# Layer 1's feed-forward, the norm after it and layer 2 put into one block, with the norm taken apart and spread over both

### Which function is being tuned?

```python
# layer 1: the second half of its sum
xn = _layernorm(x, axis=-1)
gate = jnp.einsum('bsd,hd->bsh', xn, wg)          # 128 -> 384, weights int32 / 127
up = jnp.einsum('bsd,hd->bsh', xn, wu)
x += jnp.einsum('bsh,dh->bsd', silu(gate) * up, wd)
# layer 2
xn = _layernorm(x, axis=-1)
# windowed attention: each token attends to itself and to the two tokens before it, 16 heads of 8
q, k, v = xn @ Wq.T + bq, xn @ Wk.T + bk, xn @ Wv.T + bv
att = softmax over j in (0, 1, 2) of (q * shift(k, j)).sum(per head) * scale
y = sum_j att_j * shift(v, j);  x += y @ Wo.T + bo
# feed-forward of the same xn: 128 -> 512 -> 512 -> 512 -> 128
h = silu(xn @ w1.T * s1) * (xn @ w2.T * s2)
h = gelu(h @ h1.T * hs1);  h = gelu(h @ h2.T * hs2);  x += h @ w3.T * s3
```

### What does the change do?

The three blocks become one. `norm` is replaced by a class `Norm` whose pieces the other programs call. In `ffn1` the loop has one turn less, and four places `after(0)` to `after(3)` in the order of the last chunks take the norm's pieces: aggregates and root of the first 16 tiles, their reciprocals and the normalization of chunk 0, its turn on TensorE ahead of the last `down` with its high and low part, and root and reciprocals of the other 16 tiles. In layer 2 each chunk but the last normalizes the next one: VectorE behind the low parts `pj_lo`, TensorE behind the head sums into bank 4, ScalarE behind the copy of the first head sum and VectorE behind the differences. Layer 2's loop has three turns, and the last two chunks are written out. GpSimd clears the old semaphores at the head of the one block, and adds the bias to a chunk only when its z is made. The weight parts get a semaphore that TensorE waits for. The diff, cut to its core (layer 2's programs are for the most part only moved to another indentation):

```diff
-def norm(k, tag, xh, xl):
...
-def ffn1(k, later):
+def ffn1(k, later, norm, st):
...
+    def passes(engine, gated, down, after):
+
+        gated((0, 0), (0, 1))
+        last = NCH // 2 - 1
+        with engine.Fori(0, last - 1) as j:
+            gated((j, 1), (j + 1, 0))
+            down((j, 0))
+            gated((j + 1, 0), (j + 1, 1))
+            down((j, 1))
+        gated((last - 1, 1), (last, 0))
+        after(0)
+        down((last - 1, 0))
+        gated((last, 0), (last, 1))
+        down((last - 1, 1))
+        after(1)
+        gated((last, 1), None)
+        down((last, 0))
+        after(2)
+        down((last, 1))
+        after(3)
...
+    def pe_program(pe):
...
+        def after(place):
+            if place == 2:
+                pe.wait_ge(sg_ready, (NCH - 1) * KT1 + 1)
+                norm.turn(pe, 0, 0, 0)
...
+    def act_program(act):
...
+        def after(place):
+            if place == 0:
+                norm.deviation(act, 0)
+            elif place == 2:
+                norm.high_part(act, 0, 0)
+            elif place == 3:
+                norm.deviation(act, 1)
...
+    def dve_program(dve):
...
+            if isinstance(i, int):
+                aggregate(i * TPC, TPC)
+
+        def aggregate(first, tiles):
+            dve.wait_ge(stats_done, first + tiles)
+            for t in range(first, first + tiles):
+                dve.bn_aggr(k.mv[:, t, :], k.st[:, t, :]).then_inc(norm.aggregated, 1)
+
+        def after(place):
+            if place == 0:
+                aggregate(0, TILES // 2)
+            elif place == 1:
+                norm.reciprocals(dve, 0)
+                norm.normalize(dve, 0, 0)
+            elif place == 2:
+                norm.low_part(dve, 0, 0)
+            elif place == 3:
+                norm.reciprocals(dve, 1)
...
+class Norm:
...
+    def deviation(self, act, half):
+        at = self.tiles(half)
+        act.wait_ge(self.aggregated, (half + 1) * TILES // 2)
+        act.activation(self.k.std[:, at], self.k.mv[:, at, 1], ACT.Sqrt, bias=self.k.eps[:, 0:1]).then_inc(self.std_done, 1)
+
+    def reciprocals(self, dve, half):
+        at = self.tiles(half)
+        dve.wait_ge(self.std_done, half + 1)
+        dve.reciprocal(self.k.rstd[:, at], self.k.std[:, at]).then_inc(self.rstd_done, 1)
+        dve.wait_ge(self.rstd_done, half + 1)
+
+    def normalize(self, dve, c, m):
+        k = self.k
+        dve.wait_ge(self.turned, TPC * c + TPC)
+        for t in range(TPC):
+            at = sl(c * TPC + t, 1)
+            dve.tensor_scalar(k.z8[:, m * TPC + t, :], k.x[:, at, :].rearrange("p a d -> p (a d)"),
+                              k.mv[:, at, 0:1].rearrange("p a d -> p (a d)"), k.rstd[:, at],
+                              ALU.subtract, ALU.mult).then_inc(self.z_ready, 1)
+
+    def turn(self, pe, c, bank, m):
+        k = self.k
+        pe.wait_ge(self.z_ready, c * TPC + TPC)
+        for t in range(TPC):
+            ins = pe.transpose(k.ps[:, bank, t * P:t * P + P], k.z8[:, m * TPC + t, :], k.ident[:])
+        ins.then_inc(self.turned, TPC)
+
+    def high_part(self, act, c, bank):
+        act.wait_ge(self.turned, 2 * TPC + c * TPC)
+        act.activation(self.xh[:, sl(c * CHUNK, CHUNK)], self.k.ps[:, bank, :], ACT.Copy).then_inc(self.hi_done, 1)
+
+    def low_part(self, dve, c, bank):
+        dve.wait_ge(self.hi_done, c + 1)
+        at = sl(c * CHUNK, CHUNK)
+        dve.tensor_tensor(self.xl[:, at], self.k.ps[:, bank, :], self.xh[:, at], ALU.subtract).then_inc(self.lo_done, 1)
...
+        for c in range(NCH):
+            pool.wait_ge(norm.z_ready, c * TPC + TPC)
+            xc = k.x[:, c * TPC:c * TPC + TPC, :]
...
+        pe.wait_ge(before.parts_made, 1 + len(L2_SPLIT))
...
+            pe.wait_ge(norm.lo_done, i + 1)
+            pe.wait_ge(d_ready, i + 1)
+            from_x(W_B[0], "a2q", 0).then_inc(q_mm, 1)
+            pe.wait_ge(before.added, 2 + NCH)
+            from_x(W_B[1], "a2k", 0).then_inc(q_mm, 1)
...
+                if n == 2 * KT2:
+                    head_sums()
+                    if not last:
+                        pe.wait_ge(x_added, i + 1)
+                        norm.turn(pe, i + 1, OUT_B, 1 - m)
...
+            if not last:
+                pe.wait_ge(norm.lo_done, i + 2)
...
+            act.activation(mx[:], bank(W_B[0]), ACT.Copy).then_inc(m_cp, 1)
+            if not last:
+                norm.high_part(act, i + 1, OUT_B)
...
+            if not last:
+                norm.normalize(dve, i + 1, 1 - m)
+            dve.wait_ge(m_cp, i + 1)
...
+            ins.then_inc(d_ready, 1)
+            if not last:
+                norm.low_part(dve, i + 1, OUT_B)
...
+        with dve.Fori(0, NCH // 2 - 1) as pair:
+            for m in range(2):
+                chunk(pair * 2 + m, m, False)
+        for m in range(2):
+            chunk(NCH - 2 + m, m, m == 1)
...
+        @block.gpsimd
+        def _(pool):
+            k.clear_retired(pool)
+            gated.pool(pool)
+            second.pool(pool)
...
+        @block.vector
+        def _(dve):
+            dve.sem_inc(norm.turned, TPC)
+            gated.dve(dve)
+            second.dve(dve)
```

More of the change, by code:

```diff
@@ L1775, in ffn1 @@
     xh_done, xl_done = k.sem("f1_x_hi"), k.sem("f1_x_lo")
[L1776 to L1889, removed]
-            low_part((0, 0))
-            passes(dve, gated, down)
@@ new lines, in act_program, with high_part, gated @@
+    def act_program(act):
+        def high_part(c):
+            act.activation(xh[:, c[1], :], k.xT[:, sl((c[0] * 2 + c[1]) * CHUNK, CHUNK)], ACT.Copy).then_inc(xh_done, 1)
+        def gated(c, following):
+            i = c[0] * 2 + c[1]
+            for t in range(KT1):
+                act.wait_ge(gate_mm, i * KT1 + t + 1)
+                act.wait_ge(h_ready, i * KT1 + t + 1)
+                act.activation(sg[:, t, :], k.ps[:, t, :], ACT.Silu).then_inc(sg_ready, 1)
+                if t == 0 and following is not None:
+                    high_part(following)
+        high_part((0, 0))
+        def after(place):
[5 more added lines that the diff above has]
+                norm.deviation(act, 1)
+        passes(act, gated, lambda c: None, after)
@@ L1897 @@
+    return FeedForward(pool_program, pe_program, act_program, dve_program, sp_program, added, parts_made)
 HID2 = 512
@@ L1907, in layer2_body, with layer2 @@
+def layer2(k, norm, before, kk, v, st):
+    nc, w, xh, xl = k.nc, k.w, norm.xh, norm.xl
     prep, scaled = k.sem("l2_prep"), k.sem("l2_w3_and_bias")
@@ L2628, in last_weights, with _ @@
         sp.wait_ge(arrived, 16 * len(weights))
+    k.end_layer()
+    rows_set = k.sem("stacked_rows_set3")
     layer2_parts(k, l2)
-    ffn1(k, last_weights)
+    norm = Norm(k, l2)
+    kk, v = (k.sb(f"w_{n}_sb", [P, 2, WIN - 1 + SEQ], ctx=l2) for n in "kv")
+    with ExitStack() as st:
+        gated = ffn1(k, last_weights, norm, st)
+    second = layer2(k, norm, gated, kk, v, l2)
+    with k.nc.Block() as block:
+        @block.gpsimd
[3 more added lines that the diff above has]
+            second.pool(pool)
+        @block.tensor
+        def _(pe):
+            gated.pe(pe)
+            second.pe(pe)
+        @block.scalar
+        def _(act):
+            gated.act(act)
+            second.act(act)
+        @block.vector
[3 more added lines that the diff above has]
+            second.dve(dve)
+        @block.sync
+        def _(sp):
+            gated.sp(sp)
+    k.free_retired()
 def build(nc, dram, out):
```

530 lines of the change are left out of this document (291 added, 239 removed).

### What did one profiled run look like?

One profiled execution on the slowest core, in us unless ns is written; L12 is line 12 of the kernel. 1 busy time (PEld: TensorE's weight loads), 2 busy tenths in 40 slices (PEclk: granted clock), 3 DMA queues, 4 the chain that ended last, 5 costly groups with the idle time before them and its releaser, 6 DMA issues. The chain is left out here.

```text
span 1137.5 us, 30669 instructions
## 1 busy us (share of the span) xinstructions
PE 997.3 (88%) x10716; PEld 595.2 (52%) x10717; DVE 776.0 (68%) x1398; ACT 641.1 (56%) x1144; POOL 396.3 (35%) x563
## 2 busy tenths in 40 slices
PE   5389599999869999979789999999998699999895
PEld 2256488985534555536535554555545345555442
DVE  8744145453788899637767677777777788997345
ACT  4722144442637777743256667666664377777564
POOL 2144577774065555562040000000000555555211
PEclk9689699999969999989879999999998799999998
DMA  8578945543753333351000000000005633332002
GB/s 274 210 242 264 285 124 158 148 129 94 238 171 87 111 107 107 85 168 39 1 1 1 1 0 0 1 0 0 0 0 190 209 96 103 112 111 75 2 1 74
DMA packets 166613, 114.19 MB, mean 100 GB/s; under 512 B 15732, under 2 KB 160382, under 8 KB 166546
## 3 DMA queue, kind: packets, MB, share of 16 engines
q1 hardware_dynamic: 161938, 104.40, 30.4%
q0 software_dynamic: 4608, 8.93, 2.3%
HBM read 77.04 MB, written 37.29 MB: 101 GB/s over the span
## 5 line engine op out<-in xcount | busy, mean ns | idle before, releaser
L1681 ACT ACTIVATE at_p<-banks 128x512 f32<-128x512 f32 x384 | 222.6, 597 | 86.5 <-PE banks L1552 82.6
L1696 DVE TENSOR_REDUCE at_mx<-banks 128x12 f32<-128x1536 f32 x128 | 224.2, 1758 | 30.2 <-PE banks L1537 27.9
L1488 POOL TENSOR_SCALAR_AFFINE_SELECT at_p<-at_p 128x512 f32<-128x512 f32 x256 | 159.4, 634 | 140.5 <-ACT at_p L1681 134.2
L1552 PE MATMUL banks<-at_qbl,at_kst 128*128 128x512 f16 x384 | 143.6, 392 | 1.5 <-ACT at_p L1681 1.5
L1480 POOL COPY at_va<-v_all 128x128 f32 (+1 forms) x64 | 16.7, 291 | 303.7 <-ACT v_all L1292 303.7
L1966 PE MATMUL banks<-f_h_hi,w_hi_h 128*128 128x512 f16 x256 | 97.2, 380 | 5.4 <-DVE f_h_lo L2114 2.7
L1968 PE MATMUL banks<-f_h_hi,w_lo_h 128*128 128x512 f16 x256 | 97.0, 379 | 0.0
L1967 PE MATMUL banks<-f_h_lo,w_hi_h 128*128 128x512 f16 x256 | 97.0, 379 | 0.0
L478 POOL DMA_INDIRECT expert_rows<-xn_tok,slot x64 | 65.0, 1016 | 83.0 <-DVE slot L1032 43.2
L1061 DVE TENSOR_TENSOR ex_h_sb<-ex_sg,banks 128x512 f32<-128x512 f32 x56 | 38.2, 687 | 69.1 <-ACT ex_sg L559 45.1
L1565 PE MATMUL banks<-at_p,at_va 128*32 128x256 f32 x1024 | 81.4, 379 | 0.0
(11 more groups left out here) (417 smaller groups left out, 2355.0 us busy)
## 6 DMA issues: line engine op xcount, KB each, us to landing
xnT<-kernel_padded SPq DMA_DIRECT2D x8, 1024.0 KB
at_qst<-at_q_stacked SPq DMA_DIRECT2D x32, 256.0 KB, 2.9
at_ksc<-at_k_stacked SPq DMA_DIRECT2D x32, 256.0 KB, 3.3
at_kst<-at_k_stacked SPq DMA_DIRECT2D x32, 256.0 KB, 2.8
at_qbl<-at_q_stacked SPq DMA_DIRECT2D x128, 64.0 KB, 1.9
expert_rows<-ex_h_sb SPq DMA_DIRECT2D x1, 5760.0 KB, 18.0
gate_up_then_rows<-expert_rows SPq DMA_DIRECT2D x20, 260.0 KB, 3.5
ssm_powers<-kernel_padded SPq DMA_DIRECT2D x4, 1024.0 KB, 6.7
```

What stands on the lines that cost most here:

```text
L1488: pool.affine_select(out=blk, in_=blk, compare_op=ALU.is_ge, fill=0.0, base=0, pattern=[[0, 4], [1, P]], channel_multiplier=-1).then_inc(p ...
L1552: pe.matmul(o, kst[m][:, g, kt * P:kt * P + P], qbl[m][:, g, :, qt * P:qt * P + P], start=True, stop=True).then_inc(t_mm, 1)
L1681: act.activation(dst, k.ps[:, turn_bank(old, g * 3 + n), :].rearrange("p (j q) -> p j q", j=4), ACT.Exp, scale=scale).then_inc(p_ready, 1)
L1696: dve.tensor_reduce(mx[:, batch[1], :, g * 4:g * 4 + 4].rearrange("p n j -> p j n"), k.ps[:, score_banks(batch, g), 0:3 * P].rearrange("p ...
```

### How fast was the old version?

| | us |
|---|---|
| runs of the kernel before: median of 3 | 1141.54 |
| lowest and highest of them | 1138.69 and 1145.51 |
| the profiled execution: its own time | 1139.18 |
| its span, from the first to the last instruction | 1137.5 |
| busy in the span: TensorE | 997.3 |
| VectorE | 776.0 |
| ScalarE | 641.1 |
| GpSimd | 396.3 |

### What was predicted before the run?

TensorE was taken to bound layer 2's loop, with the norm ahead of it leaving TensorE idle. 1139.18 - 16.9 - 0.55 - 1.1 + 6.1 = 1126.7, plus 1.2 for the median, gave 1128 us; range 1121 to 1136.

### What happened to the run time?

Run time went down by 1.3%.

The changed kernel takes **1126.68 us** (median of 4 runs, 1123.52 to 1127.6) against 1140.76 of the kernel before in the same comparison (1138.69 to 1145.51): a ratio of 0.9866, 95% interval 0.9829 to 0.9903. The profiled execution took 1126.9, its span is 1125.2. The forecast was 1128, range 1121 to 1136.

A forecast was written before the change was run, and what follows sets the result against it.

The forecast's parts named there:

- The place of the gain: Between the last down product and layer 2's first product: 20.60 us, TensorE working 9.38; the norm, which the change takes apart.
- Feed-forward's tail: Last feed-forward chunks: the added norm work is hidden and costs nothing; VectorE's third product ends 0.5 us ahead of need.
- The entry: Last down product to layer 2's first q product: q waits for d_ready behind VectorE's second reciprocal, starting at 559.0; gain 16.9.
- The first chunk: Layer 2's first chunk, 2.85 us over a steady one: 0.55 gained from bias adds, 1.1 from the clock.
- the bias part: First chunk: VectorE's low parts take 1.02 instead of 0.69 beside GpSimd's bias adds, now one a chunk; 0.55 us gained.
- the clock term: First chunk: half speed until 580.5 loses 2.3 us; whether the clock stays up was unknown, so half, 1.1, was taken.
- The loop: Layer 2, seven chunks: TensorE waits 0.3 for z and turns for 0.57, so 0.87 a chunk, 6.1 us more.
- VectorE's low parts wait for the later Gelu anyway: Layer 2's loop: VectorE's added low part (0.68) goes ahead of the first f_h_lo, which waits for the later Gelu.
- the margin that I followed: Layer 2's chunk end: w_y_sb ends at 647.80, TensorE wants it at 647.98 less a signal; about 0.1 us left.
- the rival of ScalarE's tail: Each chunk's tail becomes ScalarE-bound, TensorE waiting for w_y_sb: 7 x 0.72 = 5.0 us more, 1133; chance 0.20.
- The 1.2 added for the median: Whole kernel: the runs' median lies 2.4 us above the profiled execution; half of that, 1.2, was added to the sum.

### Why was the prediction right?

**The place of the gain** was read rightly: the 20.60 us of the earlier trace rows were the whole stake, and the block boundaries in it were worth nothing (21.21 with them gone and the norm whole).

**Feed-forward's tail** went as forecast: at the first added place the Silu starts 0.2 late (540.21 of the earlier trace rows plus the 1.71 by which the down products are later is 541.92, here 542.09) and nobody waits for it; VectorE's third product ends at 552.92, 1.7 ahead of the last down product, where 0.5 was forecast. One thing was read too dearly: the turn costs 0.43 there and not 0.57. That the stage is no longer than before in the table is luck: its first 6 us ran at a clock of 0.62 here and 0.55 in the profile before. The repeats of before take 54.14 and 54.51, the changed kernel again 55.96 (clock 0.52). On the table switch the Trainium skill (ScalarE: Activation LUTs, What ACT_TABLE_LOAD costs) has about 2.66 us. The trace does not agree: load and next Silu are 1.30 apart here (540.79, 542.09), and the measurement decides.

**The entry:** 16.9 forecast, 17.42 less the 0.43 of the turn measured, 16.99. Its cause, the release behind the second reciprocal in VectorE's queue, is shown: with the release moved the wait is gone.

**The first chunk:** 0.55 for the bias adds and 1.1 for the clock were forecast, 1.65. Its excess over its own period fell from 2.96 (37.52 - 34.56) to 1.70 (37.16 - 35.46), so 1.26. The two parts can be told apart by when TensorE starts the last of the 33 products ahead of the first hidden layer: 6.91 behind q at full clock (the run with filled idle time), 8.60 in the changed kernel, 9.17 in the kernel before. So the clock cost 2.26 before and costs 1.69 now. The rest of the excess, that of the low parts beside the bias adds, was 0.70 and is 0.01, with the first `f_h_lo` down from 1.02 to 0.69. The run with the norm left whole bears this out: its bias adds end ahead of q, its first `f_h_lo` takes 0.69, that last product starts 9.86 behind q, and the 2.95 of clock are its whole excess (37.51 - 34.56). So the bias part gave a little more than forecast, and the clock term was mis-sized, 0.57 instead of 1.1. It is what I had no row for and halved, and one profile does not fix it: in the two repeats of before the clock cost 1.55 and 1.92, and their first chunks take 36.89 and 37.67.

**The loop:** 6.1 forecast, 5.29 + 0.89 = 6.18 measured, but of other pieces: 0.24 + 0.49 + 0.16 instead of 0.3 + 0.57. The step that failed is the sentence that VectorE's low parts wait for the later Gelu anyway. So they do, but TensorE waits for them: the margin that I followed was that of `w_y_sb`, and the third `f_h_lo` ran out ahead of it. In the kernel before its margin was 0.86, as the timelines of VectorE and TensorE there show:

```profile
632.92 0.69 DVE L2119 TENSOR_TENSOR f_h_lo<-f_h,f_h_hi 128x512 f16<-128x512 f32 x1 [0.20 <-ACT f_h_hi L2078]
...
634.47 0.38 PE L1966 MATMUL banks<-f_h_hi,w_hi_h 128*128 128x512 f16 x1
```

The change makes this low part 1.69 later and TensorE only 0.73 (0.24 + 0.49). The run with a doubled copy shows that as the binding wait, the one with the later high part shows `w_y_sb` as the next, 0.1 behind. So the rival of ScalarE's tail was half there: not as a wait for `w_y_sb`, and for 0.16 instead of 0.72.

**The last chunk** gave 0.32 that I had not looked for. It is there in every edited kernel (36.59 to 36.61), the one with the norm left whole too, and in none of the three profiles of before (36.90 to 36.91). All edited kernels have their last chunk written out. VectorE's timeline behind the last output product (which ends at 855.52 before and at 845.10 after) places most of it:

```profile
855.67 0.69 DVE L2167 TENSOR_TENSOR x_res<-x_res,banks 128x512 f32 x1 [1.55 <-PE banks L2028]
856.52 0.87 DVE L2171 BATCH_NORM_STATS2 ln_stats<-x_res  x4 [0.15 <-DVE x_res L2167]
```

```profile
845.14 0.69 DVE L2210 TENSOR_TENSOR x_res<-x_res,banks 128x512 f32<-128x512 f32 x1 [1.43 <-PE banks L2057]
845.86 0.87 DVE L2214 BATCH_NORM_STATS2 ln_stats<-x_res 128x6 f32<-128x128 f32 x4
```

The add stands 0.04 behind the product instead of 0.15, and the statistics 0.72 behind the add instead of 0.85, together 0.24. In the loop of before, VectorE's queue holds a register operation of 71 ns for the address right ahead of each of the two; the written-out chunk has fixed addresses and none. In the changed kernel's own loop the statistics still stand 0.84 behind the add (second chunk, 633.47 and 634.31). The other 0.08 lie ahead, on TensorE. No run tried this by itself.

Together the terms of the forecast make 16.9 + 0.55 + 1.1 - 6.1 = 12.45; measured are 12.81 - 0.43 = 12.38. That they agree so closely is luck in part: the first chunk gave 0.4 less than forecast, and the last chunk 0.32 that was not. The 1.2 added for the median was of the size of what the first and last stage vary.

### What carries over to other kernels?

When pre-processing is pulled into a loop of full products, sum up its price on the engine that bounds the loop (here the turn, 0.43), and then follow each wait that the moved instructions' queues feed, not only the last one: `f_h_lo` ran out ahead of `w_y_sb`. A start signal that stands at the head of a stage's program is given only when everything ahead of it in that queue is done; giving it where its resource comes free took away 3.18 us of waiting. Idle time of TensorE can cost twice, in itself and in the clock behind it: the 3.18 us here did, and 1.6 us came back from products that nobody read; the 1.73 us at the third gate cost only themselves.

### What did the runs show of the hardware?

- The half clock can come behind the idle time and not in it: after 3.18 us without a product q's first products still follow each other 0.22 apart (2.4 GHz), and from 561.31 to 564.71 0.43 apart (1.2 GHz). In the kernel before, where TensorE idled for 5.55, it came inside the idle time. After the 1.73 at the third gate the spacing stayed at 0.22.
- Addresses from registers cost nothing here where VectorE's queue ran ahead of its work, and some time where it had just waited. Four normalizations take 1.12 us with fixed addresses (at 550.01) and 1.11 with addresses from registers (at 611.44), though eight register operations of 46 to 111 ns stand in the queue for them in each chunk of the loop: most of them run beside the low parts ahead. Behind the last output product, with one of 71 ns ahead of each, the add stands 0.11 and the statistics 0.13 later than with fixed addresses.
